# A first-tile program for the selective scans, and chunked preparation of image 0 in local attention

### What does this kernel compute?

```python
x = x + _L0_conv_ref(_gn(x), ...)   # attention
x = x + _L1_conv_ref(_gn(x), ...)   # selective scans in 8 directions
x = x + _L2_conv_ref(_gn(x), ...)   # local attention and an MLP
x = x + _L3_conv_ref(_gn(x), ...)   # scans in 4 directions, then a convolution tail
...
# L1: delta is a softplus of a projection of x, B and C are projections of x, A = -exp(A_logs)
def step(hc, inp):
    u_t, d_t, B_t, C_t = inp
    hc = hc * jnp.exp(d_t[..., None] * A[None]) + (d_t * u_t)[..., None] * B_t[:, :, None, :]
    return (hc, jnp.einsum('bkdn,bkn->bkd', hc, C_t))
...
# L3
dlt = jax.nn.softplus(dlt)
dA = dlt[..., None] * A_log[None, :, :, None, :]
phi = jnp.exp(-jnp.cumsum(dA, axis=3))
dbx = dlt[..., None] * jnp.swapaxes(b, 2, 3)[:, :, None] * xs[..., None]
h = phi * jnp.cumsum(dbx / (phi + 1e-12), axis=3)
y = jnp.einsum('bkdln,bknl->bkdl', h, c) + Ds[None, :, :, None]
...
# L2
n = jnp.linalg.norm(x_flat, axis=-1, keepdims=True)
x_n = x_flat / jnp.maximum(n, NORM_EPS)
sims = jnp.einsum('bpc,bpwc->bpw', x_n, x_n[:, idx_w, :])
top_sim, top_idx = jax.lax.top_k(jnp.where(valid[None], sims, NEG), 8)
wts = jax.nn.softmax(top_sim, axis=-1)
...
x_ln = (x_flat - mu) / jnp.sqrt(var + LN_EPS) * ln_w + ln_b
```

### What does the change do?

In the scans the first tile gets code of its own. Its weights and constants are loaded in the front stage, and the accumulator `yacc` is cleared there. VectorE copies two of the three channel groups of its x and takes over the Relu and the `1 - (1 + w)` term; TensorE puts the first two of each sum's four products into three banks ahead of the last two; the first input product is made for one channel group at a time. Decays and weights of every tile wait for their own channel group and no longer for all three.

In local attention the statistics rows of image 0 are rooted by ScalarE and inverted by VectorE chunk by chunk, in the [2, 448] rows, and spread from there. The centred products alternate between two banks, TensorE's order is by chunks, `xg` has two buffers, and the copies of values into bands have a semaphore for each band column. Images 1 to 3 keep their way.

```diff
@@ -965,6 +966,7 @@
 
         def pool(e):
             edges(e, pad, pad_zero)
+            e.memset(yacc[:], 0.0)
             e.wait_ge(w_ld, 48)
...
                 e.dma_start(xg[i][:], src[2 * pair + i]).then_inc(x_ld[i], 16)
             for t, k in ((win, "win"), (cw, "cw"), (cb, "cb")):
                 e.dma_start(t[:], D[pre + k]).then_inc(w_ld, 16)
+            e.dma_start(S["xp"][:, 0], D[pre + "xp"][0]).then_inc(s_ld, 16)
+            e.dma_start(S["dw"][:, 0], D[pre + "dw"][0]).then_inc(s_ld, 16)
+            for k in ("db", "A", "ds"):
+                e.dma_start(S[k][:], D[pre + k]).then_inc(s_ld, 16)
             for n, (kind, t, c) in enumerate(tiles):
                 if kind == "z":
                     e.wait_ge(drained, n + 1)
                     e.dma_start(zd[pair, :, c - 3, t * T:t * T + T], zst[:, c - 3, :]).then_inc(z_out[c - 3], 16)
+            e.wait_ge(s_ld, 80)
             for c in range(3):
...
@@ -1128,7 +1131,10 @@
             def proj(q):
                 k = q // NT
                 e.wait_ge(xs_ready, 3 * (q + 1))
-                e.wait_ge(xp_ld[k % 2], 32 * (k // 2 + 1))
+                if k:
+                    e.wait_ge(xp_ld[k % 2], 32 * ((k + 1) // 2))
+                if q == 0 and ratio:
+                    e.wait_ge(zeroed, 2)
                 if q:
                     e.wait_ge(x_free, use(q, "proj"))
                     e.wait_ge(total_read, 3 * q)
...
 
             def total(q, c):
                 s, X_ = q % 2, X(q, c)
-                e.wait_ge(x_free, use(q, "total", c) if q else use(q, "delta", c) + 1)
-                if ratio and q and c == 0:
+                e.wait_ge(x_free, use(q, "total", c))
+                if ratio and c == 0:
                     e.wait_ge(s_done, 48 * (q - 1) + SPARE + 1)
-                if c and q:
+                if c:
                     e.wait_ge(total_read, 3 * q + c)
                 e.wait_ge(expd, 3 * q + c + 1)
                 e.matmul(X_, K["ident"][:], dl[:, s, c, :], start=True, stop=False)
...
                 e.matmul(X_, K["ident"][:], logs(q)[:, c, :], start=False, stop=True).then_inc(x_full, 1)
+
+            def first_totals():
+                for c in range(3):
+                    e.wait_ge(x_free, use(0, "delta", c) + 1)
+                    e.wait_ge(expd, c + 1)
+                    e.matmul(X(0, c), K["ident"][:], dl[:, 0, c, :], start=True, stop=False)
+                    e.matmul(X(0, c), K["ident"][:], du[:, 0, c, :], start=False, stop=False)
+                for c in range(3):
+                    e.wait_ge(minus, 1 if ratio else c + 1)
+                    e.matmul(X(0, c), K["nident" if ratio else "ident"][:], w1[:, c, :], start=False, stop=False)
+                    e.wait_ge(logd, c + 1)
+                    e.matmul(X(0, c), K["ident"][:], logs(0)[:, c, :], start=False, stop=True).then_inc(x_full, 1)
 
             def prepare(q, r):
...
                     e.matmul(view(PS[:, YB + c, :], ro, rd), K["ident"][:], view(yacc, c * n + off, dims),
                              start=(i == 0), stop=False)
 
-            for r in range(16):
-                prepare(0, r)
-                prepare_late(0, r)
+            proj(0)
+            for c in range(3):
+                pre_delta(0, c)
+            first_totals()
             for g in range(NG):
                 q, r = divmod(g, 16)
                 if q + 1 < NQS:
@@ -1214,9 +1231,8 @@
         def act(e):
             def gather(q, c):
                 k, j, order, rev, jj = tile(q)
-                if q:
-                    e.wait_ge(x_full, use(q - 1, "proj") + 1)
-                    e.wait_ge(du_ready, 3 * q)
+                e.wait_ge(x_full, use(q - 1, "proj") + 1)
+                e.wait_ge(du_ready, 3 * q)
...
                 q, nn = divmod(g, 16)
-                e.wait_ge(x_free, use(q, "total", 2) + 1)
+                e.wait_ge(x_free, use(q, "total", c) + 1)
                 if u >= NA:
                     e.wait_ge(s_done, u - NA + 1)
...
                 q, nn = divmod(g, 16)
-                e.wait_ge(cs_ready, 3 * (q + 1))
+                e.wait_ge(cs_ready, 3 * q + c + 1)
                 if u % 48 == SPARE:
                     e.wait_ge(x_free, use(q + 1, "delta", 2) + 1 if q + 1 < NQS else use(q, "total", 2) + 1)
                 elif u >= NW:
                     e.wait_ge(s_done, weight_before(u) + 1)
-                if u == 0:
-                    e.wait_ge(zeroed, 2)
                 e.activation(PS[:, weight_bank(u), 1:TW], cs[:, q % 2, c, :], ACT.Tanh, scale=A2[:, q // NT, c, nn:nn + 1],
                              bias=K["lneps"][:]).then_inc(w_done, 1)
...
             if not ratio:
-                e.preload_act_table_set("natural_log_exp_and_others")
-            if not ratio:
-                for c in range(3):
-                    gather(0, c)
+                e.activation(A[:], A[:], ACT.Exp).then_inc(a_exp, 1)
             keep_rows(0)
-            e.wait_ge(c_ld, 48)
             for c in range(3):
                 absolute(0, c)
-                positive(0, c)
-            for step in (expo,) if ratio else (expo, one_plus, minus_w, loga):
-                for c in range(3):
-                    step(0, c)
+                expo(0, c)
             if ratio:
                 logs_together(0, 0)
+                e.preload_act_table_set("exp_and_others")
+            else:
+                for c in range(3):
+                    loga(0, c)
             for c in range(3):
                 delta(0, c)
-            if not ratio:
-                e.activation(A[:], A[:], ACT.Exp).then_inc(a_exp, 1)
             e.wait_ge(set_up, 3 if ratio else 1)
             made = weighed = 0
...
+            def first_gather(c):
+                for off, dims, ro, rd in pieces(lay.scans[0][0], 0, w):
+                    a = e.tensor_copy(view(xs, c * T + ro, rd), view(xc, c * n + off, dims))
+                a.then_inc(xs_ready, 1)
+
+            def first_positive(c):
+                e.wait_ge(first_abs, c + 1)
+                e.tensor_scalar(dl[:, 0, c, :], X(0, c), db[:, 0, c:c + 1], 0.0, ALU.add, ALU.max).then_inc(x_free, 1)
+
+            def first_less(c):
+                e.wait_ge(expd, c + 1)
+                e.tensor_scalar(w1[:, c, :], du[:, 0, c, :], 1.0, 1.0, ALU.add, ALU.subtract).then_inc(onep, 1)
+                e.wait_ge(onep, c + 1)
+                e.tensor_scalar(w1[:, c, :], w1[:, c, :], -1.0, None, ALU.mult).then_inc(minus, 1)
+
...
+                if g == 0 and c == 0:
+                    e.wait_ge(total_read, 3)
                 if ratio:
                     e.wait_ge(t2_done, u + 1)
+                elif g == 0 and c < 2:
...
-            e.wait_ge(c_ld, 48)
+            if ratio:
+                e.memset(PS[:, 0:NW, 0:1], 0.0).then_inc(zeroed, 1)
+                e.memset(PS[:, XB, 0:1], 0.0).then_inc(zeroed, 1)
+            for c in range(2):
+                first_gather(c)
             if ratio:
                 e.tensor_scalar(A2[:], A[:], 0.5, None, ALU.mult).then_inc(set_up, 1)
...
@@ -1461,17 +1499,19 @@
             e.memset(still[:], 0.0)
             if not ratio:
                 e.memset(PS[:, 0:NA, 0:1], 0.0).then_inc(zeroed, 1)
-            for s in range(48):
-                prepare(0, s)
-            if ratio:
-                e.wait_ge(x_free, use(0, "total", 2) + 1)
-                e.wait_ge(cs_ready, 3)
-                e.memset(PS[:, 0:NW, 0:1], 0.0).then_inc(zeroed, 1)
-                e.memset(PS[:, XB, 0:1], 0.0).then_inc(zeroed, 1)
             e.wait_ge(zeroed, 2 if ratio else 1)
             if not ratio:
                 e.wait_ge(a_exp, 1)
                 e.tensor_scalar(A[:], A[:], -1.0, None, ALU.mult).then_inc(set_up, 1)
+            for c in range(3):
+                first_positive(c)
+            if ratio:
+                one_less(0)
+            else:
+                for c in range(3):
+                    first_less(c)
+            for c in range(3):
+                (cumsum if ratio else inputs)(0, c)
             if ratio:
                 input2(0)
...
+            def first_input(c):
+                e.wait_ge(du_ready, c + 1)
+                if c == 0:
+                    e.wait_ge(bc_ld[0], 32)
+                e.tensor_tensor(Tr[:, 0, c, :] if ratio else Tr[:, 0, c, 1:TW], du[:, 0, c, :], BC[:, 0, 0, :],
+                                ALU.mult).then_inc(t_done if c == 2 else first_in, 1)
+
             def project(g):
                 e.wait_ge(s_done, 3 * g + 3)
...
-            for r in range(4):
-                prepare(0, r)
-            e.memset(yacc[:], 0.0).then_inc(y_init, 1)
-            for r in range(4, 16):
-                prepare(0, r)
-            input1(0)
+            gather(0, 2)
+            for c in range(3):
+                if ratio:
+                    inputs(0, c)
+                first_input(c)
             input1(1)
...
             yacc = chip.sb(ctx, "yacc", [128, 3 * H * w])
```

(148 more changed lines are left out.)

30 lines of the change are left out of this document (11 added, 19 removed).

### Where does the old version spend its time?

How to read it: one execution, slowest core, us unless ns; L and a number is a source line. 1 busy time by engine, 2 the same in 40 slices (tenths; PEclk the granted TensorE clock), 3 DMA queues, 4 the chain that set the end, 5 groups by cost and what they waited for, 6 DMA issues and landing times. The chain is left out here.

```text
span 15381.0 us, 186027 instructions
## 1 busy us (share of the span) xinstructions
PE 13046.6 (85%) x37976; PEld 5688.6 (37%) x37976; DVE 14110.4 (92%) x19320; ACT 12013.6 (78%) x26353; POOL 12417.0 (81%) x6706
## 2 busy tenths in 40 slices
PE   8999799999999889999999968777777777777777
PEld 3333244444444334444444435433333333333333
DVE  7778699999999989999999967899999979999998
ACT  6777678788888667778888855599989858989896
POOL 1111599999999879999999962499999858999996
PEclk9999899999999999999999988899999888999988
DMA  2110244444444334444444432233333213333331
GB/s 39 29 29 14 70 121 121 122 120 120 120 119 120 107 108 121 121 121 121 120 120 120 120 94 60 59 91 89 90 88 88 82 45 87 90 89 88 88 88 46
DMA packets 543997, 1416.88 MB, mean 92 GB/s; under 512 B 135310, under 2 KB 191782, under 8 KB 539286
## 3 DMA queue, kind: packets, MB, share of 16 engines
q1 hardware_dynamic: 542850, 1404.99, 32.1%
HBM read 1323.40 MB, written 58.30 MB: 90 GB/s over the span
## 5 line engine op out<-in xcount | busy, mean ns | idle before, releaser
L1187 PE MATMUL PS<-Hc,ident 128*128 128x448 f32 x16128 | 7117.1, 581 | 1466.2 <-POOL Hc L1548 1391.8
L1539 POOL TENSOR_TENSOR Tr<-du,BC 128x1344 f32<-128x1344 f32 x2688 | 6898.3, 2566 | 34.8 <-DVE du L1392 34.6
L1187 PEld LDWEIGHTS PS<-Hc,ident 128*128 128x128 f32 x16128 | 3090.4, 200 | 5366.1 <-issue 2795.0
L1548 POOL TENSOR_TENSOR Hc<-Hr,BC 128x896 f32<-128x896 f32 (+2 forms) x2688 | 4410.4, 1641 | 203.5 <-DVE Hr L1444 197.2
L1301 ACT ACTIVATE PS<-dl,A 128x448 f32<-128x448 f32 x5376 | 3401.9, 633 | 1024.3 <-DVE Hr L1444 696.1
L1444 DVE TENSOR_TENSOR_SCAN Hr<-PS,Tr 128x449 f32<-128x449 f32 x2688 | 2896.1, 1077 | 4.1 <-ACT PS L1301 3.2
L1444 DVE TENSOR_TENSOR_SCAN PS<-PS,Tr 128x449 f32<-128x449 f32 x2688 | 2837.0, 1077 | 64.5 <-ACT PS L1301 56.9
L1444 DVE TENSOR_TENSOR_SCAN Hr<-Ar,PS 128x449 f32<-128x449 f32 x2240 | 2418.0, 1080 | 0.0
L1313 ACT ACTIVATE PS<-cs,lneps,A 128x448 f32<-128x448 f32 x2688 | 1929.1, 719 | 130.2 <-DVE Hr L1444 75.9
L1451 DVE TENSOR_TENSOR Hc<-PS,BC 128x448 f32<-128x448 f32 x3136 | 1824.1, 606 | 0.0
L1424 DVE SCALAR_TENSOR_TENSOR PS<-PS,Tr 128x448 f32<-128x448 f32 x2688 | 1651.5, 614 | 156.5 <-ACT PS L1313 143.0
(11 more groups left out here) (268 smaller groups left out, 15065.1 us busy)
## 6 DMA issues: line engine op xcount, KB each, us to landing
BC<-bcscratch SPq DMA_DIRECT2D x5376, 224.0 KB, 3.6
zscratch<-zst SPq DMA_DIRECT2D x84, 224.0 KB, 1.9
bcscratch<-rows SPq DMA_DIRECT2D x336, 56.0 KB, 1.7
z<-zscratch SPq DMA_DIRECT2D x28, 672.0 KB, 5.0
rb<-rows SPq DMA_DIRECT2D x12, 1176.0 KB, 7.0
xg<-mid SPq DMA_DIRECT2D x12, 1176.0 KB, 7.9
xr<-mid SPq DMA_DIRECT2D x56, 168.0 KB, 2.7
rl<-rows SPq DMA_DIRECT2D x56, 168.0 KB, 3.3
```

The source lines that it names most:

```text
L1187: e.matmul(PS[:, YB + c, 0:T], K["ident"][:], Hc[:, g % NHC, c, :], start=False, stop=(nn == 15)).then_inc(y_done, 1)
L1539: e.tensor_tensor(Tr[:, g % NTR] if ratio else Tr[:, g % NTR, :, 1:TW], du[:, q % 2], b, ALU.mult).then_inc(t_done, 1)
L1548: e.tensor_tensor(Hc[:, g % NHC, m:3], Hr[:, g % NH, m - FIRST_SB:3 - FIRST_SB, 1:TW], c_, ALU.mult).then_inc(hp_done, 1)
```

### How long did it take before?

| | before |
|---|---|
| time, median of 3 | 15374.49 us (15372.82 to 15376.32) |
| profiled execution | 15382.9 us, span 15381.0 us |
| VectorE busy (DVE) | 14110.4 us, 92% |
| TensorE busy (PE) | 13046.6 us, 85% |
| GpSimd busy (POOL) | 12417.0 us, 81% |
| ScalarE busy (ACT) | 12013.6 us, 78% |
| TensorE's mean granted clock | 0.939 of full speed |

### Faster or slower?

New time over old: 0.9959, so close to no change.

The kernel after takes 15309.05 us (15298.97 to 15318.11) against 15374.49 us (15363.32 to 15376.83) before, median of 5 runs each: 65.4 us less. The ratio is 0.9959, 95% interval 0.9946 to 0.9971, that is 45 to 83 us. The prediction said 15300 us, 15282 to 15320.

What follows compares the result with a forecast made beforehand. No engine was taken as saturated around the change: serial chains ahead of the steady, VectorE-bound loops set the time. Scans 36 plus local attention 39 made 75 us, 15374.5 to about 15300 us, range 15282 to 15320.

Steps and rivals of the forecast that it cites:

- The steady loops keep their price: Loops behind each start: VectorE, 92% busy, keeps its work; looser waits for decays and weights give nothing where it is packed.
- The way it could have ended slower: New order and buffer places cost each of some 8,000 VectorE scans 12 ns, about 100 us, for 15400; slower 0.01.
- The scans' term: First tile of the four scan stages: 8 us less per L1 pair, 10 us per L3 pair, together 36 us.
- The first product: TensorE's first product in the scans' first tile starts about 1.7 us earlier, with weights resident and copies split.
- the lower end of the forecast's gain: Part of the range covering a slow clock under the sums' matmuls in the scans, 4 us less gain per pair.
- Local attention's term: Image 0's start: chunks inverted in place bring tile 2 from near 9249 to near 9208, 39 us less after catching up.
- a catching up: Local attention: about 2 us taken off the gain for catching up in the old kernel.
- The price of the new step: Local attention, image 0: a reciprocal of 448 columns takes 3 to 4 us, fitting behind TensorE's products of a chunk.

### Why was the prediction right, and where its terms were not?

**The main cause.** Two serial stretches that had nothing to overlap with were shortened. In local attention the start of image 0, from the issue of its load to tile 4, went from 120.2 to 69.0 us; the local part of the change alone gained 52.4 us (32 to 71), beside 65.4 for the whole. The four stretches from a front to the first scan together lost 28.7 us in the trace, and that part alone gained 16.0 us (3 to 29).

**The steady loops keep their price: right.** The forecast was that VectorE's loops would neither gain from the looser waits nor lose. From the first scan to the end of the loops the four pairs took 11753.9 us after and 11747.8 before, where the other kernels that were run spread from 11740.5 to 11748.7, and a scan 1077 to 1079 ns for 1077 to 1080. The way it could have ended slower, 12 ns more for each scan, did not come.

**The scans' term, 36 us: too large.** It was put at 8 us for a pair of images in L1 and 10 us for one in L3. The traces show 6.7, 6.8, 7.7 and 7.6, so 28.7 us, and the part alone gained 16.0 us in the median. The first product came 1.7 us sooner after the front's end, as forecast. The next steps did not all shorten the chain. Absolute value and Relu read the same bank from two engines now, and the program lets each exponential wait for VectorE's Relu, though it reads only what the absolute value wrote:

```profile
1794.78 0.69 DVE L1438 TENSOR_SCALAR dl<-PS,db 128x448 f32<-128x448 f32 x1 [5.23 <-ACT du L1253]
...
1795.50 0.58 ACT L1264 ACTIVATE du<-du 128x448 f32<-128x448 f32 x1 [0.75 <-DVE dl L1438]
...
1796.22 1.83 PE L1168 MATMUL PS<-dl,ident 128*128 128x448 f32 x2
```

This is the timeline of the kernel after in L1's first pair. ScalarE idles 0.75 us ahead of each of three exponentials, which is the Relu's 0.69 us and little more. From the first absolute value to the end of the last exponential it took 5.7 us, where it had taken 4.7 before with the Relus on itself. Only the first of these waits lies ahead of TensorE's sums. From 1796.2 us on TensorE ran their 24 products without a wait, the first 5.8 us of them at half the clock:

```profile
1796.20:1802.00 5.80, 5.78 (x8) 2.80 (x9) 3.45 (x8) 3.76 (x7) 0.00 (x0) 0.52 0.89 229
1802.00:1808.30 6.30, 6.30 (x18) 3.22 (x17) 1.25 (x2) 1.12 (x3) 1.23 (x2) 1.00 1.05 228
```

The columns are start and end, length, busy time and count of TensorE, its weight loads, VectorE, ScalarE and GpSimd, then TensorE's granted clock (1.00 is 2.4 GHz), DMA share and GB/s. A pair of products took 1.83 us at the start and 0.92 at full clock. The sums of the kernel before began with 4.8 us at 0.51 too, so the low clock is no new cost, but in the new order it stands in the chain that decides; the lower end of the forecast's gain had allowed 4 us a pair for it. How much each of the two took from the term was not measured separately. Most of the miss lies in L3, 2.3 us in each pair for 1.3 in L1, and its cause there stays open.

**Local attention's term, 39 us: too small.** The part alone gained 52.4 us, but the 39 lie inside its interval (32 to 71), so it is the trace that shows the miss: in the kernel after, tile 2 (counted from 0) came 50.9 us sooner after the start of the stage, and tile 4 51.2 us. The forecast had VectorE free of the statistics 55.5 us after the start and at tile 2, after two tiles and the sum of x in 10 us, at 65.5 us. It was free at 50.3 us and at tile 2 at 58.1 us. That the statistics themselves would end sooner, with two banks and an order by chunks, had no term; up to 3.7 us of these 5.2 go with TensorE's clock, as the windows at the end of this text show. And what was compared with it, VectorE's row near 9249 us in the kernel before, was tile 1's mask; tile 2's stood at 9251.6, 109.0 us after the start. So the term compared two different tiles, took off 2 us more for a catching up that the traces don't show, and was about 12 us too low. The price of the new step was nearly right: a reciprocal of 448 columns, put at 3 to 4 us, took 2.94 us. The Trainium skill, page "VectorE: DVE Perf Modes", section "First, the fixed hardware budget", says that the reciprocal is an iterative divide with a repeat count of 8. No run here shows the divide itself; the trace has 2.94 us beside 0.34 us for the clamp of the same row.

**The two errors offset each other, and that is luck.** By the medians of the parts alone it was 20 us too much on the scans and 13 us too little on local attention; by the traces it was 7 too much and 12 too little. Both left the sum (75 forecast, 65.4 measured) inside the range. A total in range did not show that its terms were right; the parts run alone and the traces did.

**Why local attention gained more than one wait.** It looked as if the 33.2 us that VectorE waited for image 1's x was one cost and the detour of the statistics through memory another. They are links of one queue: the statistics rows, their spreads, the band copies and the load of x all left in order from one engine. Its rows in the kernel before, spreads, first and last band column, then x of image 1:

```profile
9200.67 19.45 SPq L2775 DMA_DIRECT2D rl<-rows  x14
9220.17 0.89 SPq L2757 DMA_DIRECT2D FE<-FR  x1
...
9234.31 3.29 SPq L2761 DMA_DIRECT2D FE<-FR  x4
9237.70 0.44 SPq L2732 DMA_DIRECT2D xg<-mid  x1
```

With a second buffer for x alone, its load issued ahead of this queue, tile 0's gather (TensorE's products over the band copies) then waited 16.28 us for the band copies; the kernel gained 8.6 us (-6 to 20). With the statistics inverted by chunks and one buffer it gained 21.0 us (6 to 34), and VectorE waited 26.11 us for x. With two buffers, a semaphore for each band column and the first column's copies ahead of the last spread it gained 26.2 us (11 to 40), and the gather waited 0.82 us. Up to tile 4 the halves gave 17.3 and 21.8 us, the whole local part 47.6. That the whole gives more than the sum of its halves rests on these traces and their waits; the medians (8.6 and 21.0 for 52.4) point the same way within wide intervals.

**What stays open: the clock after tile 4.** From tile 4 on, local attention does the same work in all these kernels, and took 510.1 to 538.0 us. The windows, with the columns as above, end some 20 us before L3's first sum and show the granted clock beside it; first the kernel before, then the one with chunks and one buffer, then the one with two buffers and the band copies' semaphores and order:

```profile
9262.70:9768.60 505.90, 475.81 (x2534) 305.44 (x2535) 413.14 (x1019) 273.96 (x684) 118.64 (x171) 0.93 0.20 51
```

```profile
9239.90:9730.00 490.10, 459.58 (x2535) 293.65 (x2536) 413.44 (x1019) 273.25 (x685) 120.07 (x171) 0.96 0.19 53
```

```profile
9233.00:9750.30 517.30, 481.33 (x2533) 307.53 (x2534) 412.75 (x1019) 274.01 (x684) 120.22 (x175) 0.92 0.19 51
```

VectorE's busy time is 413 us in each, TensorE's follows the clock from 460 us at 0.96 to 481 at 0.92. The kernel after had 0.95 and 515.9 us. That is 10 us of the 81 by which its trace was shorter. Whether the change has a part in it is open: the three kernels with chunks took 510.1, 515.9 and 520.8 us from tile 4 on and the five without 523.4 to 538.0, with one trace of each. Keeping TensorE busy in the idle time ahead of tile 1 neither raised the clock in the next 38 us (0.60, for 0.69 before) nor moved the time (ratio 1.0001, 0.9991 to 1.001). What decides the clock was not found. The Trainium skill, page "TensorE: Matmul & The Clock Gate", section "What's actually happening", calls the number of matmuls ahead of the full clock "run-variable"; the traces agree in so far as the same code of local attention had 0.84 in one kernel and 0.50 in two others, in the windows at the end of this text.

### What carries over to other kernels?

A stage's start is a chain, and what looks like a single long wait in it is often the last of several transfers in one queue: take one away and the next in order becomes the wait, so cost the whole queue in order of issue, and expect halves of such a change to gain less than the whole. Check the terms of a forecast by running the parts alone where its total comes out right. When an operation moves to another engine to shorten a chain, look at what the next step really has to wait for: here the exponentials waited for the moved Relu (0.69 us each), and the three groups took ScalarE 5.7 us in place of 4.7.

### What did the runs show of the hardware?

TensorE's granted clock differed in the same code. In the preparation of image 0, from 25 us after the start of local attention on, the kernel after had 0.84 over 25 us. The kernel with the same local attention and the old scans had 0.50 over the same stretch, and so had the one with chunks and one buffer of x, both with TensorE busier:

```profile
9157.50:9182.50 25.00, 14.93 (x51) 4.75 (x49) 22.50 (x14) 13.97 (x26) 9.33 (x11) 0.84 0.24 65
```

```profile
9168.50:9193.50 25.00, 23.77 (x48) 7.23 (x47) 20.21 (x12) 12.90 (x25) 7.29 (x8) 0.50 0.19 49
```

```profile
9166.57:9191.57 25.00, 23.77 (x49) 7.23 (x47) 20.56 (x12) 12.89 (x26) 7.66 (x9) 0.50 0.15 52
```

The 51 products of the first took 14.93 us, mostly at 2.4 GHz, and the 48 and 49 of the others 23.77 us at 1.2 GHz. At 0.50 VectorE waited three times 0.71 us and once about 0.35 us for statistics rows between its reciprocals, at 0.84 not at all. Tile 0's mask came 50.3 us after the start of the stage in the first, 54.0 and 53.6 in the others, so up to 3.7 us of the start go with the clock.
